# A vision block on 8 cores: gate rows by way of device memory, roots of two weights, and mask products on ScalarE

**Profile.** One profiled execution on the slowest core, in us unless ns is written; L12 is line 12 of the kernel. 1 busy time (PEld: TensorE's weight loads), 2 busy tenths in 40 slices (PEclk: granted clock), 3 DMA queues, 4 the chain that ended last, 5 costly groups with the idle time before them and its releaser, 6 DMA issues.

```text
span 664.6 us, 7653 instructions; the slowest of 8 cores (658.7 to 664.6 us)
## 1 busy us (share of the span) xinstructions
PE 425.1 (64%) x2474; PEld 340.2 (51%) x2474; DVE 211.0 (32%) x923; ACT 203.5 (31%) x657; POOL 306.0 (46%) x473
## 2 busy tenths in 40 slices
PE   8876679888747744995586449974643366532453
PEld 5764457576535634774465247753423265432342
DVE  1524354566521321665133114651220042000001
ACT  0145355556323322454233223641321011000000
POOL 3089999988935333489463143994300003000000
PEclk9777778789578757897876677996756778766875
DMA  7901000000588885003888870028888800888883
GB/s 223 283 22 38 18 19 20 20 0 2 16 27 28 30 26 20 1 2 11 28 27 30 28 43 2 2 8 28 28 30 28 33 12 1 26 26 30 27 27 45
DMA packets 13720, 21.89 MB, mean 33 GB/s; under 512 B 2376, under 2 KB 10992, under 8 KB 13424
## 3 DMA queue, kind: packets, MB, share of 16 engines
q1 hardware_dynamic: 13680, 21.40, 50.9%
HBM read 10.55 MB, written 1.20 MB: 18 GB/s over the span
## 4 chain that ended last, share of the span: by engine, by line
SPq 33%; PE 22%; POOL 15%; issue 10%; DMA 9%; DVE 7%; ACT 2%; POOLq 1%; DVEq 0%
SPq L387 22%; SPq L388 10%; DMA gate<-small_t 8%; PE bank L877 5%; POOL bias_tile L459 4%; PE bank L1041 4%; POOL own_tile L453 4%; PE bank L942 3%; POOL comb L469 2%; PE bank L887 2%; PE bank L972 2%; POOL bias_tile L464 2%; PE bank L955 2%; PE bank L996 2%; DMA x<-in_x 1%
## 5 line engine op out<-in xcount | busy, mean ns | idle before, releaser
L453 POOL TENSOR_SCALAR own_tile<-ident,diff 98x98 f32<-98x98 f32 x192 | 101.8, 548 | 147.6 <-DVE low L734 134.6
L1041 PE MATMUL bank<-w_out,hid 128*98 128x192 f32 x448 | 110.3, 394 | 74.5 <-ACT hid L597 73.0
L548 ACT ACTIVATE probs<-probs,low 98x196 f32<-98x196 f32 x192 | 86.5, 453 | 169.8 <-DVE low L734 169.6
L1041 PEld LDWEIGHTS bank<-w_out,hid 128*98 128x98 f32 x448 | 84.6, 204 | 84.0 <-ACT hid L597 78.2
L807 DVE SCALAR_TENSOR_TENSOR hid<-bank,gate 128x392 f32<-128x392 f32 x48 | 26.7, 565 | 285.3 <-DMA gate<-small_t 132.9
L459 POOL TENSOR_SCALAR bias_tile<-near_masks,diff 98x112 f32<-98x112 f32 x192 | 105.0, 564 | 0.0
L877 PE MATMUL bank<-x2t,w_fc 128*128 128x392 f32 (+1 forms) x280 | 80.0, 425 | 28.3 <-DVE hid L807 28.3
L877 PEld LDWEIGHTS bank<-x2t,w_fc 128*128 128x128 f32 (+1 forms) x280 | 61.3, 230 | 30.4 <-DVE hid L807 29.3
L724 DVE SCALAR_TENSOR_TENSOR bank<-wide_masks,diff,bank 98x140 f32<-98x140 f32 x192 | 60.7, 362 | 43.4 <-PE bank L942 43.4
L955 PE MATMUL bank<-ident,probs 98*98 98x98 f32 x384 | 58.0, 287 | 23.2 <-DVE hid L807 19.9
L734 DVE CUSTOM_DVE_ANT_0 probs<-bank,bias_tile 98x196 f32<-98x196 f32 x192 | 61.2, 356 | 36.2 <-POOL bias_tile L464 35.7
(11 more groups left out here) (93 smaller groups left out, 379.5 us busy)
## 6 DMA issues: line engine op xcount, KB each, us to landing
gate<-small_t SPq DMA_DIRECT2D x32, 196.0 KB, 22.3
x<-in_x SPq DMA_DIRECT2D x16, 294.0 KB, 4.5
gate<-small_t SPq DMA_DIRECT2D x32, 98.0 KB, 18.4
gate<-in_w_fc SPq DMA_DIRECT2D x1, 1792.0 KB, 10.0
w_out<-in_w_out SPq DMA_DIRECT2D x1, 1344.0 KB
out<-h SPq DMA_DIRECT2D x8, 147.0 KB
hid<-in_w_qk SPq DMA_DIRECT2D x1, 640.0 KB, 8.2
w_tok<-in_w_tok SPq DMA_DIRECT2D x1, 576.0 KB, 4.8
```

Source lines behind the costliest of these rows:

```text
L453: pool.tensor_scalar(own_tile[:, buf, e, half, :], ident[0:HALF, 0:HALF], diff[:, pair % 2, 2 * img + half, at:at + 1], None, ALU.mult)
L548: last = nc.scalar.activation(probs[:, N % PROB_BUFS, half, :], probs[:, N % PROB_BUFS, half, :], ACT.Exp, bias=low[:, N % PROB_BUFS, half ...
L1041: last = nc.tensor.matmul(y_bank(f, b)[0:HALF, (t % 2) * C:(t % 2 + 1) * C], hid[:, j, t * HALF:(t + 1) * HALF], w_out[:, j, :], start=n = ...
```

**Starting point.**

| | before |
|---|---|
| median time, 3 runs | 666.87 us (666.51 to 667.07) |
| the profiled execution's own time | 666.4 us |
| its span on the slowest core | 664.6 us (other cores from 658.7 us) |
| TensorE busy, matmuls | 425.1 us (64%) |
| GpSimd busy | 306.0 us (46%) |
| VectorE busy | 211.0 us (32%) |
| ScalarE busy | 203.5 us (31%) |
| the chain that ended last: gate DMAs, queued (L387, L388) and landing | 22%, 10% and 8% of the span |
| the root of the weights in that chain (L469) | 5.46 us each time |
| first root begins, second, third, fourth | 162.1, 298.5, 434.8, 557.3 us |

**Reference program.**

```python
# tokens: 64 images, 196 patches of 16x16x3 each, projected to 192 channels
h = patches(images) @ W + b
# attention, 12 heads of 16; the bias of a query-key pair depends on the bucket (0, 1, 2 or 3) of their distance
x = layernorm(h)
q, k, v = (x @ qkv_w.T), q scaled by 16 ** -0.5
attn = softmax(q @ k.T + take(q @ rpe_w, bucket))
h = h + (attn @ v) @ proj_w.T + proj_b
# feed-forward: one shared expert, and 8 routed ones of which each token takes 2
xf = layernorm(h)
scores = sigmoid(xf @ router_w.T)
idx = top_k(scores + balance_bias, 2)
tw = scores[idx] / (scores[idx].sum() + 1e-20)
combine = (one_hot(idx, 8) * tw).sum(1)                  # gate of each token and expert
y = square(relu(xf @ w1[e])) @ w2[e]                     # for all 8 experts e
h = h + square(relu(xf @ w_fc_sh)) @ w_proj_sh + (y * combine).sum(experts)
```

**Patch.** The 8 gate rows are first stored to a tensor in device memory (gate_rows), and the 16 DMAs that spread them read from there, each pair of them in the other order. VectorE works out the two weights of each token (weight), GpSimd takes the root of these two (98x8 values in place of 98x32), and VectorE multiplies them with the one-hot rows and adds the two. The eight products of masks and columns of each unit are written by ScalarE at the end of the even half-steps (mask_products); GpSimd only adds the two tiles.

```diff
--- before.py
+++ after.py
@@ -218,7 +218,7 @@
         low_rows = sb("low_rows", [128, 1])
         expert_no = sb("expert_no", [HALF, TILES, EXPERTS])
         minus_half = sb("minus_half", [HALF, TILES])
-        plus_half = sb("plus_half", [HALF, TILES * EXPERTS])
+        plus_half = sb("plus_half", [HALF, 2 * TILES])
 
         x = sb("x", [128, TILES, KX, HALF])
         h = sb("h", [HALF, PAIRS, TILES, C])
@@ -253,13 +253,15 @@
         top_no = sb("top_no", [HALF, TILES, 8])
         hot = sb("hot", [HALF, 2, TILES, EXPERTS])
         kept = sb("kept", [HALF, 2, TILES, EXPERTS])
-        weight_sum = sb("weight_sum", [HALF, 3, TILES])
-        comb = sb("comb", [HALF, 3, TILES, EXPERTS])
+        weight = sb("weight", [HALF, 3, 2, TILES])
+        weight_sum = sb("weight_sum", [HALF, 2, TILES])
+        comb = sb("comb", [HALF, TILES, EXPERTS])
         small_t = sb("small_t", [LAST_ROWS + EXPERTS, PT])
         gate = sb("gate", [128, RT, PT])
         hid = sb("hid", [128, HT, PT])
         spacer = sb("spacer", [HALF, 1])
 
+        gate_rows = nc.dram_tensor("gate_rows", (PAIRS, EXPERTS, PT), f32).ap()
         comb_t, logits_t = small_t[0:EXPERTS, :], small_t[LAST_ROWS:LAST_ROWS + EXPERTS, :]
 
         bank = [ctx.enter_context(nc.psum_tensor(f"bank{i}", [128, 512], f32)) for i in range(8)]
@@ -286,7 +288,7 @@
         inv_ready, inv_wide_ready = sem("inv_ready"), sem("inv_wide_ready")
         logits_in, routing, comb_wide, comb_root, comb_ready = (
             sem("logits_in"), sem("routing"), sem("comb_wide"), sem("comb_root"), sem("comb_ready"))
-        gate_in = [sem(f"gate_in_{i}") for i in range(RT)]
+        gates_out_done, gate_in = sem("gates_out_done"), [sem(f"gate_in_{i}") for i in range(RT)]
         hid_ready = sem("hid_ready")
         y_done = [sem("y_done_0"), sem("y_done_1")]
         y_in, y_stored = sem("y_in"), sem("y_stored")
@@ -375,17 +377,19 @@
             def gates(f):
 
                 emptied(sp, "gt", f)
+                sp.dma_start(gate_rows[f], comb_t).then_inc(gates_out_done, 16)
                 if f:
                     emptied(sp, "fc", f - 1, RT - 1)
                 else:
                     sp.wait_ge(fc_low_ready, len(FC_LOW_AT))
+                sp.wait_ge(gates_out_done, 16 * (f + 1))
                 for e in range(EXPERTS):
                     tile, second = divmod(3 * e, 2)
-                    source = comb_t[e:e + 1, :]
+                    source = gate_rows[f, e:e + 1, :]
                     whole, part = (tile + 1, tile) if second else (tile, tile + 1)
                     rows = slice(64, 128) if second else slice(0, 64)
-                    sp.dma_start(gate[:, whole, :], source.unsqueeze(1).to_broadcast([1, 128, PT])).then_inc(gate_in[whole], 16)
-                    sp.dma_start(gate[rows, part, :], source.unsqueeze(1).to_broadcast([1, 64, PT])).then_inc(gate_in[part], 16)
+                    sp.dma_start(gate[rows, part, :], source.to_broadcast([64, PT])).then_inc(gate_in[part], 16)
+                    sp.dma_start(gate[:, whole, :], source.to_broadcast([128, PT])).then_inc(gate_in[whole], 16)
 
             load([(w_tok[:], a["w_tok"])], w_tok_in)
             load_x(0, 0)
@@ -439,26 +443,7 @@
 
             def bias_of(U):
 
-                pair, img, u = unit(U)
                 buf = U % TILE_BUFS
-                if u == 0:
-                    emptied(pool, "v", pair, img)
-                if U == 0:
-                    pool.wait_ge(masks_in, 16 * len(mask_loads))
-                if U >= TILE_BUFS:
-                    pool.wait_ge(max_ready, 4 * (U - TILE_BUFS) + 4)
-                for e in range(2):
-                    for half in range(2):
-                        at = head_of(U, e) * NEAR
-                        pool.tensor_scalar(own_tile[:, buf, e, half, :], ident[0:HALF, 0:HALF],
-                                           diff[:, pair % 2, 2 * img + half, at:at + 1], None, ALU.mult)
-                for e in range(2):
-                    for half in range(2):
-                        lo, hi = window(half, 1)
-                        at = head_of(U, e) * NEAR + 1
-                        last = pool.tensor_scalar(bias_tile[:, buf, e, half, lo:hi], near_masks[:, half, lo:hi],
-                                                  diff[:, pair % 2, 2 * img + half, at:at + 1], None, ALU.mult)
-                last.then_inc(own_ready, 1)
                 pool.wait_ge(own_ready, U + 1)
                 own_cols = bias_tile[:, buf].rearrange("q e i (b c) -> q e (i b) c", c=HALF)[:, :, 0::3, :]
                 pool.tensor_tensor(own_cols, own_cols, own_tile[:, buf], ALU.add).then_inc(bias_ready, 1)
@@ -466,7 +451,7 @@
             def root(f):
 
                 pool.wait_ge(comb_wide, f + 1)
-                pool.tensor_tensor(comb[:, 1].rearrange("q t e -> q (t e)"), comb[:, 0].rearrange("q t e -> q (t e)"),
+                pool.tensor_tensor(weight[:, 2].rearrange("q a t -> q (a t)"), weight[:, 1].rearrange("q a t -> q (a t)"),
                                    plus_half[:], ALU.pow).then_inc(comb_root, 1)
 
             pool.memset(minus_half[:], -0.5)
@@ -550,6 +535,30 @@
                         bias=low[:, N % PROB_BUFS, half:half + 1], scale=-1.0,
                         accum_out=prob_sum[:, pair % 2, 2 * img + half, n:n + 1])
                 last.then_inc(probs_ready, 1)
+
+            def mask_products(U):
+
+                pair, img, u = unit(U)
+                buf = U % TILE_BUFS
+                if u == 0:
+                    emptied(act, "v", pair, img)
+                if U == 0:
+                    act.wait_ge(masks_in, 16 * len(mask_loads))
+                    act.wait_ge(constants_set, 1)
+                if U >= TILE_BUFS:
+                    act.wait_ge(max_ready, 4 * (U - TILE_BUFS) + 4)
+                for e in range(2):
+                    for half in range(2):
+                        at = head_of(U, e) * NEAR
+                        nc.scalar.activation(own_tile[:, buf, e, half, :], ident[0:HALF, 0:HALF], ACT.Copy,
+                                             scale=diff[:, pair % 2, 2 * img + half, at:at + 1])
+                for e in range(2):
+                    for half in range(2):
+                        lo, hi = window(half, 1)
+                        at = head_of(U, e) * NEAR + 1
+                        last = nc.scalar.activation(bias_tile[:, buf, e, half, lo:hi], near_masks[:, half, lo:hi], ACT.Copy,
+                                                    scale=diff[:, pair % 2, 2 * img + half, at:at + 1])
+                last.then_inc(own_ready, 1)
 
             def probst_out(N):
 
@@ -642,6 +651,8 @@
                         gates_out(task[1])
                     elif task[0] == "fc_w":
                         fc_high(task[1])
+                if not odd and 0 <= S + 2 < ALL_UNITS:
+                    mask_products(S + 2)
 
         @block.vector
         def _(dve):
@@ -783,19 +794,21 @@
                                                    top_no[:, :, best:best + 1].to_broadcast([HALF, TILES, EXPERTS]),
                                                    ALU.is_equal)
                 then(last)
-                then(nc.vector.tensor_tensor(kept[:, 0], hot[:, 0], hot[:, 1], ALU.add))
-                then(nc.vector.tensor_tensor(kept[:, 1], kept[:, 0], sig[:, 2], ALU.mult))
-                then(nc.vector.tensor_reduce(weight_sum[:, 0], kept[:, 1], AX.X, ALU.add))
-                then(nc.vector.tensor_scalar(weight_sum[:, 1], weight_sum[:, 0], 1e-20, None, ALU.add))
-                nc.vector.reciprocal(weight_sum[:, 2], weight_sum[:, 1]).then_inc(comb_ready, 1)
+                then(nc.vector.tensor_tensor(kept[:], hot[:], sig[:, 2:3].to_broadcast([HALF, 2, TILES, EXPERTS]), ALU.mult))
+                then(nc.vector.tensor_reduce(weight[:, 0], kept[:], AX.X, ALU.add))
+                then(nc.vector.scalar_tensor_tensor(out=weight_sum[:, 0], in0=weight[:, 0, 0], scalar=1e-20, in1=weight[:, 0, 1],
+                                                    op0=ALU.add, op1=ALU.add))
+                then(nc.vector.reciprocal(weight_sum[:, 1], weight_sum[:, 0]))
+                nc.vector.tensor_tensor(weight[:, 1], weight[:, 0], weight_sum[:, 1:2].to_broadcast([HALF, 2, TILES]),
+                                        ALU.mult).then_inc(comb_wide, 1)
+
+            def kept_gates(f):
+
+                dve.wait_ge(comb_root, f + 1)
+                nc.vector.tensor_tensor(kept[:], hot[:], weight[:, 2].unsqueeze(3).to_broadcast([HALF, 2, TILES, EXPERTS]),
+                                        ALU.mult).then_inc(comb_ready, 1)
                 dve.wait_ge(comb_ready, 2 * f + 1)
-                nc.vector.tensor_tensor(comb[:, 0], sig[:, 2], weight_sum[:, 2].unsqueeze(2).to_broadcast([HALF, TILES, EXPERTS]),
-                                        ALU.mult).then_inc(comb_wide, 1)
-
-            def kept_gates(f):
-
-                dve.wait_ge(comb_root, f + 1)
```

(18 more changed lines are left out.)

**Predicted.** The prediction took the spreading of the gate rows to bound the kernel. Its sum was 666.9 - 126 (three overlapped stretches) - 52 (last stretch) - 14 (root) - 12 (mask products) = 463 us, range 435 to 495.

**Effect.** The kernel now needs 31.5% less time.

The kernel with the change took 457.6 us (median of 4 runs, 455.54 to 459.43), against 666.97 us before; the ratio is 0.685, with a 95% interval of 0.681 to 0.689. The profiled execution has a span of 454.5 us on its slowest core.

The account below looks back on a forecast made before the run.

Parts of the forecast that it names:

- the mask products: First attention stretch: moving GpSimd's products to ScalarE, about 280 ns each, 107 us in all, gives 12 us back.
- The main cause: Gate-row spreading, four times 90 us at 27 GB/s, rereads one partition's row; the change makes it 10 to 20 us.
- The three overlapped stretches: Gate stretches with attention beside them: TensorE then bounds them at 46 us, about 42 us back each, 126 in all.
- the tail: Last gate stretch: TensorE's 36.1 us become about 32, plus 6 for store and first landing; 52 us back.
- The smaller root: GpSimd's root of the routing weights, once per pair: about 3.5 us saved four times, 14 in all.
- The 6 us for store and first landing: Last gate stretch: storing the gate rows and waiting for the first gate DMA to land takes 6 us.
- GpSimd's lead in the first attention stretch: First attention stretch: GpSimd led the chain, so relieving it gives 12 us back, partly eaten by ScalarE's queue.
- The other side: Gate stretches: device memory serves the row no faster than 27 GB/s, store adds 5 us each; about 680 us, chance 0.02.

**Why the prediction was right in sum and wrong on the mask products.**

**The main cause, right.** The prediction said that the spreading of the gate rows bounds the kernel, 90 us for each of 4 pairs, because one row of one SBUF partition is read over and over. With the rows sent by way of device memory and nothing else changed the kernel took 451.6 us in place of 666.5, so this is the whole of the gain of 209 us and more. With as many packets and bytes read from 128 partitions of SBUF, without device memory, it took 446.7 us, and a 196 KB gate DMA landed in 2.3 us in place of 22.3. That was one run, with other numbers in the gates. So what was slow is neither the destination nor SBUF as a source, but a single source partition: 200,704 bytes in 7.48 us are 27 GB/s, with the 16 DMA engines 83% busy. The Trainium skill, page "SBUF — State Buffer", section "Door 1: The DMA port swizzle", says that DMA bandwidth depends on how many of 16 ports the partitions of a transfer reach, and puts one port at about 27.2 GB/s; the 27 GB/s of the gate stretches agree with that. The trace names no ports; no run here varied the number of source partitions between 1 and 64, and in both fast runs a leading dimension of 1 in the source went together with the single partition.

**The three overlapped stretches and the tail, undersized.** The three stretches between one root of the weights and the next hold a gate stretch of 90 us each, with attention beside it; the tail is what follows the last root. The prediction took 42 us off each of the three and 52 off the tail, 178 in all; with the rows alone the three shrank by 48, 48 and 53 us and the tail by 65, 214 in all. In the first two it assumed that TensorE would run as between the old gate stretches, at a granted clock of 0.88; it ran at 0.92 and 0.94. (Its own terms, 90 less 46, also give 44 and not 42.) The third ran at 0.88 as assumed, but was given the 50.5 us of TensorE's work of the first, where the kernel before has 40.4:

```profile
444.00:534.00 90.00, 40.35 (x205) 31.35 (x203) 14.98 (x59) 18.42 (x57) 17.29 (x30) 0.69 0.84 31
```

By the prediction's own working, 40.4 us at 0.69 would have given back about 54 us. In the tail the clock was 0.92 with the rows alone, where it had been 0.71; the prediction left its 36.1 us of TensorE at 0.73 nearly as they were (32), and kept all that stood ahead of and behind the 90 us. From the last root to the end TensorE's busy time fell from 43.8 to 32.9 us for the same 178 matmuls, and the whole tail from 107 to 43 us. The 6 us for store and first landing were about right: in the kernel with the change the store was issued at 416.2 us, and the first gated tile began at 423.4.

**The smaller root, right.** It was put at 3.5 us four times, 14 in all. The root went from 5.46 to 1.64 us, and between two kernels that differ in the arithmetic of the weights alone the time went from 451.6 to 437.7 us, 13.9 us; VectorE's wait for the root fell by 13.4 us.

**The mask products, wrong in sign.** This step failed: "GpSimd led the chain in the first attention stretch, where I expect 12 us back, partly eaten by ScalarE's queue." Moved to ScalarE alone, in the kernel before, they cost 20.4 us (686.9 against 666.5 us); in the kernel with the change they cost 19.9 us (457.6 against 437.7 us with them on GpSimd). The price of one was nearly right: 303.3 us of ScalarE's time after against 203.5 before, where 107 us had been forecast for the 384 products. The mistake was to look only at ScalarE's total, far below TensorE's, and not at what the products would stand ahead of. With the same products in blocks of four, one block at the end of each half-step and the first head's half a step earlier, the kernel took 438.0 us with ScalarE as busy as before (303.0 us). So the cost was their place in ScalarE's order and not its total. One way it costs can be seen in the trace: eight products, 2.3 us, stood ahead of a copy that TensorE's next product waits for, and TensorE's waits for that copy are 24.8 us with the change and 1.0 us with the products on GpSimd. But in blocks of four they are still 16.6 us, so this wait directly accounts for only 8 of the 20 us that they won back; VectorE's waits for the finished bias tile fell as well, from 21.7 to 13.6 us, and the granted clock rose, in the second stretch from 0.92 to 0.96. Whether it was the length of the block or its earlier half that counted stays open. GpSimd's lead in the first attention stretch was real but small: with the small blocks that stretch ended 5 us earlier than with the products on GpSimd, and the later stretches and the tail gave it back.

**Why the sum came out.** 463 us were predicted and 457.6 measured because two errors nearly cancel, which is luck: 37 us too little (178 for 215) for the gate rows, and 32 us too much for the mask products (12 gained where 20 were lost).

**The other side.** The prediction's way to a slower kernel, device memory serving the same row no faster than 27 GB/s, did not happen: in one fortieth of the span of the kernel after, in a gate stretch, the core moved 215 GB/s, with each row read 192 times, and the store with its wait took 1.5 us and not 5.

**What to carry to other kernels.**

When a DMA spreads a small tile over many partitions, look at its rate and not at its bytes: a broadcast from one SBUF partition ran at 27 GB/s here; storing the 12 KB to device memory first, 1.5 us with the wait, cut the queue's time for 294 KB from 11.3 to 1.1 us. When work is moved to an engine with free time, ask which results of that engine others wait for, and what stands ahead of them in its order: the same 384 instructions cost 20 us in blocks of eight and nothing in blocks of four, half of them issued half a step earlier. Take a bundle of changes apart: here one part gave more than the whole bundle, and another took 20 us back.

**What the runs showed of the hardware.**

- Reading one SBUF partition over and over was a limit for all 16 DMA engines together: they were 83% busy while they moved 27 GB/s; with the source in 128 partitions all packets of the queue together took 15.9% of the engines' 444.9 us, in place of 50.9% of 664.6 us.
- Device memory served the same 1,568 bytes 192 times, on all 8 cores, with no sign of a limit like that: a gate DMA of 196 KB landed in 5.6 us, a load of 294 KB in 4.8.
- GpSimd's pow took 5.46 us for 98x32 values and 1.64 us for 98x8 (float32), which is 0.16 us for each of the 24 columns saved.
- TensorE's granted clock was 0.71 in a tail that waited for DMAs (the engine busy 44 of 107 us) and 0.96 in the same tail without the waits (32 of 41 us).
- A product of a 98x98 mask and a column took ScalarE 369 ns from start to end, but only 293 ns of its time (56.3 us busy for 192, as they overlap); on GpSimd, in the kernel before, it took 548 ns, and 530 ns of its time (101.8 us for 192).
